# Early-fusion block on 8 cores: where the second group's sum over states is made

### Which function is being tuned?

```python
def selective_scan(z, W_xproj, W_dt, b_dt, A_log, D_skip):
    xdbl = einsum('bld,kd->blk', z, W_xproj)
    dt_in, Bm, Cm = split(xdbl, [DT_RANK, DT_RANK + D_STATE], axis=-1)
    dt = softplus(einsum('blr,dr->bld', dt_in, W_dt) + b_dt)
    A = -exp(A_log)
    A_bar = exp(dt[..., None] * A)
    Bx = (dt * z)[..., None] * Bm[:, :, None, :]
    # h[t] = A_bar[t] * h[t-1] + Bx[t], along the tokens, for each of 16 states
    _, h = associative_scan(comb, (A_bar, Bx), axis=1)
    y = einsum('blds,bls->bld', h, Cm) + D_skip * z
    return y
```

### What does the change do?

In group B the units sum_s and y are gone. After each hc, GpSimd adds the product to acc (which holds D_skip * z) in SBUF, with a new unit "add"; the end of each add frees the ring buffer, and the last of them releases group A's weight copies and B's output product. ScalarE copies u of group B into PSUM banks 0 and 1 once ("up"), and from the third state on VectorE's bx reads u there; from the second state on GpSimd's hc no longer waits for the next bx. Group A is as before, except that its last hc now waits for group B's first bx. The work lists of the four engines change by these units alone. Cut to its core:

```diff
-BXB = 2
+BXB, UP = 2, 2
...
             self.sums[g] = bank
             self.at[ring] += GB
-            self.tenant[BXB:BXB + GB] = [("bx", g, 0)] * GB
-            unit = ("y", g, 0)
+            self.tenant[0:4] = [("bx", G - 1, 0)] * 4
+            return bank, before
...
-        "A.norm B.norm A.setup*2 A.hc*16 B.hc*2 A.norm B.hc*7 A.norm B.hc*7 B.norm*2 A.x5 A.norm B.x5 B.norm")}
+        "A.norm B.norm A.setup*2 A.hc*16 B.hc B.add B.hc B.add A.norm B.hc B.add B.hc B.add B.hc B.add B.hc B.add "
+        "B.hc B.add B.hc B.add B.hc B.add A.norm B.hc B.add B.hc B.add B.hc B.add B.hc B.add B.hc B.add B.hc "
+        "B.add B.hc B.add B.norm*2 A.x5 A.norm B.x5 B.norm")}
...
+        def u_in_psum():
+
+            return P[:, 0:2, :].rearrange("p k n -> p (k n)")[:, 0:MD * N]
...
                     if k == 0:
-                        pe.wait_ge(e_y.sem, e_y.at(g))
+                        if g < G - 1:
+                            pe.wait_ge(e_y.sem, e_y.at(g))
+                        else:
+                            pe.wait_ge(s_add.sem, s_add.at(g))
...
+                elif kind == "up":
+
+                    act.wait_ge(s_u.sem, s_u.at(g))
+                    act.wait_ge(e_y.sem, e_y.at(g - 1))
+                    A(u_in_psum(), zu[g][:, :, :].rearrange("p m n -> p (m n)"), ACT.Copy).then_inc(s_up.sem, 1)
...
-                    T.tensor_tensor(padded(bx_in_psum()),
-                                    toks(zu[g][:, :, :]), b_or_c(j, 0), ALU.mult).then_inc(s_bx.sem, 1)
+                    u = toks(zu[g][:, :, :])
+                    if g and k >= UP:
+                        dve.wait_ge(s_up.sem, 1)
+                        u = u_in_psum().rearrange("p (m b l) -> p m b l", m=MD, b=GB)
+                    T.tensor_tensor(padded(bx_in_psum()), u, b_or_c(j, 0), ALU.mult).then_inc(s_bx.sem, 1)
...
                     pool.wait_ge(s_h.sem, j + 1)
-                    if k < S - 1:
+                    if j < S + UP - 1:
                         pool.wait_ge(s_bx.sem, j + 2)
                     v = padded(ring[:, j % NRING, :])
                     Q.tensor_tensor(v, v, b_or_c(j, 1), ALU.mult).then_inc(s_hc.sem, 1)
+                elif kind == "add":
+
+                    j = S * g + k
+                    pool.wait_ge(s_hc.sem, j + 1)
+                    if k == 0:
+                        pool.wait_ge(s_acc0.sem, s_acc0.at(g))
+                    else:
+                        pool.wait_ge(s_add.sem, j)
+                    y = toks(acc[g][:, :, :])
+                    Q.tensor_tensor(y, y, padded(ring[:, j % NRING, :]), ALU.add).then_inc(s_add.sem, 1)
                 elif kind == "setup" and k == 0:
```

More of the change, by code:

```diff
@@ L150 @@
         "A.conv B.conv A.tr A.z*3 B.tr A.xp B.z A.dt*3 B.z*2 B.xp A.sum_s*2 B.dt A.sum_s B.dt A.sum_s B.dt "
-        "A.sum_s*12 A.wout*3 B.sum_s*2 A.tr B.sum_s A.gu*2 B.sum_s A.gu*2 B.sum_s*2 A.dn*3 B.sum_s*3 A.tr A.qp*3 "
-        "A.v A.qk B.sum_s A.qk*5 B.sum_s A.qk*4 B.sum_s A.qk*2 A.v*2 A.S A.v B.sum_s A.S*2 B.sum_s A.S*5 A.mt "
-        "A.pl B.sum_s A.mt A.S2*2 B.sum_s A.S2*2 A.pl B.wout*3 A.ctx A.S2*4 B.tr A.sum B.gu*4 A.ctx B.dn A.sum "
[5 rows of a table removed]
+        "A.sum_s*12 A.wout*3 A.tr A.gu*4 A.dn*3 A.tr A.qp*3 A.v A.qk*12 A.v*2 A.S A.v A.S*7 A.mt A.pl A.mt A.S2*4 "
+        "A.pl B.wout*3 A.ctx A.S2*4 B.tr A.sum B.gu*4 A.ctx B.dn A.sum B.dn*2 A.ow*3 A.tr B.tr A.m1 B.qp*3 B.v "
+        "B.qk*2 A.m1 B.qk*4 A.m1 B.qk*5 A.m1 B.qk B.v*2 B.S B.v A.m1 B.S*2 A.m1 B.S A.m2 B.S*2 A.m2 B.S*2 A.m2 "
+        "B.mt B.pl B.S2*2 A.tr B.S2*2 A.gate B.mt A.e1*3 A.cbt A.e1*2 A.b2*3 A.e1 B.ctx A.e1*2 B.sum A.e1*4 B.pl "
+        "A.eo B.S2*2 A.eo*2 B.S2*2 A.e1*4 B.ctx A.e1*2 B.sum A.eo*2 B.ow*3 A.eo B.tr A.e1*2 B.m1*6 A.e1*2 B.m2*3 "
+        "A.e1*2 A.eo*3 B.tr A.eo B.gate A.eo B.e1*6 B.cbt A.eo B.b2*3 B.e1*6 B.eo*3 B.e1*6 B.eo*3 B.e1*6 B.eo*6"),
     ACT_: in_order(
         "A.tr A.z*3 B.tr A.acc A.xp B.z A.dt*3 A.dtend B.z*2 A.dec B.acc A.dec*5 B.xp A.dec B.dt A.dec B.dt*2 "
-        "A.dec B.dtend A.dec*7 B.dec*6 A.tr B.dec A.gu B.dec A.gu B.dec A.gu*2 B.dec*3 A.tr B.dec A.qp*3 B.dec "
[4 rows of a table removed]
+        "A.dec B.dtend A.dec*7 B.dec*3 B.up B.dec*3 A.tr B.dec A.gu B.dec A.gu B.dec A.gu*2 B.dec*3 A.tr B.dec "
[4 rows of a table added]
     DVE_: in_order(
@@ L171 @@
         "B.rec B.bx A.norm A.x3 A.scale B.rec B.bx B.rec B.bx A.qp*3 B.rec B.bx B.rec B.bx B.rec B.bx A.S B.rec "
-        "B.bx A.S*7 B.rec A.pl B.y A.w1 A.pl B.wout A.w1 B.wout*2 B.norm B.scale A.sum B.gu*4 B.dn A.sum B.dn*2 "
+        "B.bx A.S*7 B.rec A.pl A.w1 A.pl B.wout A.w1 B.wout*2 B.norm B.scale A.sum B.gu*4 B.dn A.sum B.dn*2 "
         "B.norm A.ow*3 B.scale B.x3 B.qp*3 B.S*4 A.m2 B.S*2 A.m2 B.S*2 A.m2 A.norm B.pl A.scale A.xs A.gate A.top "
@@ L356, in early_fusion_program @@
         s_bx, s_h, s_hc = signal("bx", S), signal("h", S), signal("hc", S)
+        s_up = signal("u_in_psum", 1)
         s_add, e_y = signal("y_added", S), signal("y_evac", YB)
@@ L499, in bank_of @@
                 for kind, g, k in before:
-                    if kind == "y":
-                        pe.wait_ge(e_y.sem, e_y.at(g))
-                    elif kind == "bx":
+                    if kind == "bx":
                         pe.wait_ge(s_h.sem, s_h.at(g))
```

### What did one profiled run look like?

One profiled execution on the slowest core, in us unless ns is written; L12 is line 12 of the kernel. 1 busy time (PEld: TensorE's weight loads), 2 busy tenths in 40 slices (PEclk: granted clock), 3 DMA queues, 4 the chain that ended last, 5 costly groups with the idle time before them and its releaser, 6 DMA issues.

```text
span 378.7 us, 4802 instructions; the slowest of 8 cores (370.6 to 378.7 us)
## 1 busy us (share of the span) xinstructions
PE 298.0 (79%) x1758; PEld 218.1 (58%) x1758; DVE 230.8 (61%) x393; ACT 167.1 (44%) x333; POOL 83.6 (22%) x66
## 2 busy tenths in 40 slices
PE   3478707655554797697788899996999999999997
PEld 3456403322231554454465676675788878879997
DVE  2351239999998788899745664185563502386572
ACT  1016924874052442282064105706668142396760
POOL 0115005555634533454102003002000100200000
PEclk9859865999999699899568999996799999999999
DMA  7699463444622221140000000000042020013230
GB/s 182 170 284 323 164 109 74 92 92 92 95 61 61 63 64 60 31 89 4 0 3 0 2 0 3 0 2 0 2 164 66 2 62 2 0 34 136 64 87 23
DMA packets 15855, 26.13 MB, mean 69 GB/s; under 512 B 1812, under 2 KB 12480, under 8 KB 15832
## 3 DMA queue, kind: packets, MB, share of 16 engines
q1 hardware_dynamic: 15832, 25.82, 26.6%
HBM read 25.12 MB, written 0.51 MB: 68 GB/s over the span
## 4 chain that ended last, share of the span: by engine, by line
PE 51%; DVE 27%; DMA 8%; ACT 6%; issue 4%; POOL 2%; SPq 1%; DVEq 0%; ACTq 0%; POOLq 0%
PE P L517 12%; DVE ring L1087 11%; DVE P L1078 6%; PE P L522 6%; PE P L523 5%; PE P L582 4%; DMA state_rows<-xd 3%; DVE mf L1131 2%; PE P L719 2%; PE P L743 2%; PE P L744 2%; PE P L742 2%; PE P L667 2%; PE P L720 2%; PE P L721 2%
## 5 line engine op out<-in xcount | busy, mean ns | idle before, releaser
L582 PE MATMUL P<-ring,ident 128*128 128x423 f32 x128 | 59.7, 594 | 40.2 <-POOL ring L1208 40.2
L1208 POOL TENSOR_TENSOR ring<-ring,bc 128x846 f32<-128x846 f32 x32 | 59.2, 1849 | 88.6 <-DVE P L1078 81.1
L752 ACT ACTIVATE abar<-dt,negA 128x282 f32<-128x282 f32 x96 | 43.5, 521 | 51.7 <-DVE ring L1087 40.0
L582 PEld LDWEIGHTS P<-ring,ident 128*128 128x128 f32 x128 | 24.4, 209 | 67.7 <-POOL ring L1208 51.3
L1087 DVE TENSOR_TENSOR_SCAN ring<-abar,P 128x852 f32<-128x852 f32 x32 | 61.6, 1925 | 0.8
L1078 DVE TENSOR_TENSOR P<-zu,bc 128x846 f32<-128x846 f32 x32 | 33.6, 1049 | 12.1 <-DMA bc<-state_rows 8.9
L752 ACT ACTIVATE ge<-P,vec 128x282 f32<-128x282 f32 x48 | 24.2, 511 | 20.2 <-PE P L723 20.0
L1187 POOL TENSOR_TENSOR sm<-sm,half 128x6 f32<-128x6 f32 (+1 forms) x8 | 8.8, 1097 | 104.2 <-DVE sm L904 45.8
L517 PE MATMUL P<-ew,ge 128*128 128x192 f32 (+1 forms) x144 | 25.3, 329 | 0.1
L517 PEld LDWEIGHTS P<-ew,ge 128*128 128x128 f32 (+1 forms) x144 | 20.3, 161 | 3.6 <-issue 1.0
L1131 DVE TENSOR_REDUCE mf<-P 71x6 f32<-71x846 f32 (+1 forms) x16 | 15.7, 1029 | 9.6 <-PE P L631 9.6
(11 more groups left out here) (187 smaller groups left out, 617.8 us busy)
## 6 DMA issues: line engine op xcount, KB each, us to landing
bc<-state_rows SPq DMA_DIRECT2D x32, 282.0 KB, 3.5
ew<-in_ew SPq DMA_DIRECT2D x6, 768.0 KB, 4.8
ew<-in_ew SPq DMA_DIRECT2D x6, 576.0 KB, 4.0
w_mw<-in_mw SPq DMA_DIRECT2D x1, 768.0 KB
pT<-in_cw SPq DMA_DIRECT2D x2, 288.0 KB, 3.6
w_mw<-in_mw SPq DMA_DIRECT2D x1, 576.0 KB
w_wgf<-in_wgf SPq DMA_DIRECT2D x1, 512.0 KB, 5.7
w_wup<-in_wup SPq DMA_DIRECT2D x1, 512.0 KB, 6.5
```

The source lines that it names most:

```text
L582: last = mm(P[:, bank + i, 0:YW], ident[:, :], h[:, YW // L * i:YW // L * (i + 1), 1:LP], start=(k == 0), stop=(k == S - 1))
L752: return nc.scalar.activation(out_, in_, func, **kw)
L1208: Q.tensor_tensor(v, v, b_or_c(j, 1), ALU.mult).then_inc(s_hc.sem, 1)
```

### How fast was the old version?

| what | value |
|---|---|
| time, median of 3 | 379.05 us |
| the profiled execution's own time | 380.5 us |
| its span on the slowest core, core 4 | 378.7 us |
| spans of the 8 cores | 370.6 to 378.7 us |
| TensorE busy (matmul) | 298.0 us, 79% |
| VectorE busy | 230.8 us, 61% |
| ScalarE busy | 167.1 us, 44% |
| GpSimd busy | 83.6 us, 22% |

### What was expected?

While group B scans, VectorE and group A's TensorE products were taken to share the pace, with GpSimd's 3.7 us a state bounding A's second root. Terms -1 - 2 - 3 + 2, less contention, gave -3 us: 376 us, range 371 to 382.

### What happened to the run time?

The edit cost 1.1% of the run time.

The changed kernel takes 382.97 us (median of 4 runs), the kernel before 378.84 us on the same chip: a ratio of 1.0107, 95% interval 1.0075 to 1.0139. It is 4.1 us slower.

A forecast was written before the change was run, and what follows sets the result against it.

The forecast's parts named there:

- the start of group B's scan: Handover from A to B: A's last product waits for B's first bx, so B's recurrence starts some 2 us later.
- the estimate above: Group A's second root: GpSimd at 3.7 us a state, 36 us from near 114 us, hardly before 151 us against 152.43.
- my sum: Forecast total: -1 - 2 - 3 + 2, about -4 us, less a little contention: -3 us; -1 is up to A's second root.
- a little contention: VectorE's two-operand SBUF work beside GpSimd: contention there lowers the gain from about 4 us to 3 us.
- one pass in place of a sum that waited for TensorE: End of the scan: a GpSimd pass of 1.83 us replaces a sum of 2.38 us that waited for TensorE's order; gain 3 us.
- a gain of 2 us from the sums that left: Behind A's second root: no sums between group A's score products on TensorE, a gain of about 2 us.
- 2 us for the lower clock: Group A's products on TensorE: without the sums it idles more, and products at the lower clock level cost 2 us.
- the case that the lower clock held through most of A's FFN and score products: Slower case: lower clock over some 10 us of TensorE's full-clock work, then about 383 us; chance of slower 0.31.

### Why was the prediction wrong?

I predicted 376 us, a gain of 3 us, with a range of 371 to 382 us; the change made the kernel 4.1 us slower, 382.97 us.

The main cause of the slower time is the handover from group A to group B. One condition in the change makes group A's last product with C, on GpSimd, wait for group B's first product of u with B, on VectorE. With that wait undone and all else of the change kept, the kernel took 378.14 us, a ratio to the kernel before of 0.9982 (0.9947 to 1.0016). With that wait alone put into the kernel before, it took 382.67 us, a ratio of 1.0096 (1.0055 to 1.0137), and the whole change has 1.0107.

The step that failed is the one on the start of group B's scan: I saw this wait, put it at some 2 us and wrote that it "is within the estimate above", as if the slack ahead of the root of group A's second normalisation took it up. Nothing took it up: on core 5 that root came 3.9 us later after VectorE's product for u (52.1 us against 48.2 us), where my sum had it 1 us earlier. The product waited 3.23 us, group B's first recurrence came 2.5 us late, and by the second recurrence 5.0 us were lost (2.3 to 5.0 us over the eight cores). The second half came of TensorE: idle for 3.4 us ahead of the last sum and for 1.2 us behind it, it ran A's output product in 5.74 us instead of 3.28 us, and VectorE adds that product to the residual ahead of the next recurrence. The granted clock in that product was 0.56, close to the lower level of 1.2 GHz, against 1.00 before. With matmuls added that kept TensorE busy there, the second recurrence was 2.3 us late on all eight cores. On the Trainium skill's page "TensorE: Matmul & The Clock Gate", Part 1, the array's clock is halved after idle time and given back after busy time; the trace agrees in direction, 5.74 us against 3.28 us for the same 18 recorded matmuls, though on cores 1 and 6 the same idle time ahead of the last sum brought no slower matmul.

The estimate for that second root rested on GpSimd setting the pace, at 3.7 us a state. It did not: between 102 and 195 us it stood idle 27.2 us, waiting for VectorE, and from the third to the tenth recurrence of core 5 a state took 4.8 us, beyond the 3.6 us of GpSimd's two passes. The size of one pass was right (1.78 us measured, 1.83 us assumed).

That the dropped sums free time fits the runs. With the wait undone and GpSimd's add cut to 8 of 141 tokens, which leaves out most of group B's sum, the kernel took 373.65 us, a ratio of 0.9874, about 5 us below the kernel before. (That kernel also has u in PSUM and GpSimd's products released earlier; what each of these gives was not tried.) But the full second pass takes about 4 of these 5 us back, as the kernel with the wait undone and the full add shows, and I had only "a little contention" for that. Two ways of it are seen with the wait undone: the root of A's first normalisation stands behind a pass, so that VectorE waits 2.52 us for it instead of 1.00 us with the short add, and VectorE's small work on SBUF operands is held until GpSimd's pass ends. How the 4 us divide between these and the later last add was not tried.

At the end of the scan I had forecast 3 us from one pass in place of a sum that waited for TensorE. Core 5 gained 2.2 us: from group B's 16th recurrence to the work behind the sum it took 7.3 us instead of 9.6 us. For group A's score products I forecast a gain of 2 us from the sums that left, less 2 us for the lower clock. On core 5 the 10th to the 12th recurrence took 9.2 us instead of 7.2 us, a loss of 2 us, and the 12th to the 16th gained 0.2 us. In that stretch a matmul of the packed q and k products takes 1.15 us, and 0.64 us behind a busy stretch, and with TensorE kept busy by added matmuls the 10th to the 12th recurrence took 7.2 us again; but the two kernels with added matmuls delayed other work, so the net price of the clock behind the handover stays open. The low clock there is not what makes the change slower: the kernel with the wait undone has as low a mean clock (0.871 to 0.889) as the changed one (0.865 to 0.882) and is 1.2% faster by the ratios, and the kernel before with the wait has 0.905 to 0.931 and is about as slow as the changed one. I had named some 383 us for the case that the lower clock held through most of A's FFN and score products; that the measured 382.97 us meets this number is chance, as the loss came at the handover.

So the account is: about 5 us won by the dropped sums and what goes with them, about 4 us given back by GpSimd's second pass, and about 5 us lost at the handover.

### What carries over to other kernels?

When a condition on a loop's end changes, follow the last turn of one group into the first of the next: a wait that costs nothing inside the loop can tie two groups together where the next engine has nothing else to do. Count such a delay in full until a row shows the slack that takes it up, and look for a second loss behind it: here idle time of TensorE was followed by slower matmuls on six of eight cores. Work moved to an engine that looks idle is not free where that engine also does short work that others wait for; the share of busy time does not show it.

### What did the runs show of the hardware?

A VectorE instruction of three columns can be held until GpSimd's pass ends. In the changed kernel, core 5, timeline:

```profile
119.83 1.77 POOL L1232 TENSOR_TENSOR acc<-acc,ring 128x846 f32<-128x846 f32 x1
...
120.23 1.39 DVE L910 TENSOR_TENSOR sm<-mv 128x3 f32<-128x3 f32 x1
...
152.78 1.77 POOL L1232 TENSOR_TENSOR acc<-acc,ring 128x846 f32<-128x846 f32 x1
153.13 1.44 DVE L921 TENSOR_SCALAR sm<-mv 128x3 f32<-128x3 f32 x1
...
```

VectorE's tensor_tensor over 3 columns, both operands in SBUF, starts at 120.23 us and ends at 121.62 us, when GpSimd's pass ends (121.60 us); with GpSimd's add cut to 8 of 141 tokens it takes 0.16 us. The tensor_scalar, with one tile as input, ends at 154.57 us, GpSimd's pass at 154.55 us. The product for u, over 846 elements, takes 2.55 us beside GpSimd's pass and 1.04 us without one. The bx that reads u in PSUM takes 1.05 us beside a pass, and the recurrence, which has one operand in PSUM, 1.92 us. On the Trainium skill's page "SBUF — State Buffer", section "Who interferes with whom", a VectorE instruction with two SBUF inputs contends with a GpSimd instruction that reads SBUF, and whichever comes second waits for all of the other; the rows of the two tensor_tensor instructions with both operands in SBUF agree, while the tensor_scalar, with one tile as input, is held too, which that sentence does not cover.
